# A vision tower on one core: head outputs by token, normalizations earlier in ScalarE's iteration, another order of the tail

### What is the reference?

```python
h = tok(x)                                  # two noisy linears, gate, W3, position code
# attention, on layernorm(h): q == k; v; 8 heads of 16 features; sequences of 64 tokens
score = -(qsq[..., :, None] + qsq[..., None, :] - 2.0 * dots)
attn = softmax(100.0 * score / (a * bmax + 1e-10), axis=-1)
out = einsum('bhts,bhsd->bhtd', attn, v)    # head outputs
h = h + out.reshape(b, t, 128) @ W_proj + b_proj
# experts, on layernorm(h)
sel = sigmoid(xt @ expert_sel.T)            # 32 experts
sel_val, sel_idx = top_k(sel, 2)
out = einsum('teh,te,ehv->tv', relu(einsum('td,edh->teh', xt, keys)), w, values)
h = h + out
```

### What does the change do?

Head outputs: v is kept by token (`v_tok`, the 128 tokens of a tile on the partitions) in place of the block-diagonal `vbd`. The head product is a matmul per sequence, 64 rows by 64 queries by 17 columns, twice as many as before, and its output has the tile's 128 tokens on the partitions. The projection is one 128x128 matmul per tile with one weight `wp`. ScalarE copies v with one instruction where it had two of 64 partitions.

Normalizations: in the loop, `ln1_apply` stands after the first two exponentials of an iteration, for group g+2, where it stood at the iteration's end, for group g+3. The additions of the projection's bias on GpSimd shift by one group.

Tail: on ScalarE the copy of the first expert chunk stands before the second normalization's root, and on VectorE and TensorE the routing of the last two groups stands later among the chunks. The key copies and the block-0 return positions (`d_pos_y(0)`) leave the last iteration of the loop. The combining of results begins after key copy 24, not 22.

```diff
-    COMBINE_AT = 22
+    COMBINE_AT = 24
...
             def e_v(g, q):
...
-                for b in range(2):
-                    r = slice(L * b, L * b + L)
-                    act.activation(
-                        vbd[r, g % 2, 2 * q:2 * q + 2, b, 0:HEADS * VW]
-                        .rearrange("p t (h v) -> p t h v", v=VW)[:, :, :, 0:HD],
-                        qv_half(g, q)[r, :, 1], ACT.Copy).then_inc(S["v_copied"], 1)
+                act.activation(v_tok[:, g % 2, 2 * q:2 * q + 2, :, 0:HD], qv_half(g, q)[:, :, 1], ACT.Copy)\
+                   .then_inc(S["v_copied"], 1)
...
                 e_exp(g, 0)
                 e_exp(g, 1)
+                if 1 <= g < GROUPS - 2:
+                    ln1_apply(g + 2)
                 if nxt:
                     e_sq(g + 1, 0)
...
                     e_bT(g + 1)
-                if g + 3 < GROUPS:
-                    ln1_apply(g + 3)
...
             for r in range(4):
                 e_exp(G, r)
+            f_xT(0)
             e_rstd2(G - 1)
-            f_xT(0)
             f_xT(1)
+            f_h(0)
+            e_oT(G)
             e_x2(G - 1)
-            f_h(0)
-            e_sel(G - 1)
-            e_oT(G)
             f_xT(2)
             f_h(1)
+            e_sel(G - 1)
+            e_rstd2(G)
...
-                if g == GROUPS - 2:
-                    key_copy(0)
-                    key_copy(1)
-                    d_pos_y(0)
...
             d_route(G - 2)
+            key_copy(0)
             d_ln2(G - 1)
-            d_ln2_apply(G - 1)
+            key_copy(1)
             d_o(G, 0)
             d_o(G, 1)
-            d_top(G - 1)
+            d_ln2_apply(G - 1)
             key_copy(2)
             d_ln2(G)
+            d_top(G - 1)
+            d_ln2_apply(G)
             d_route(G - 1)
-            d_ln2_apply(G)
             key_copy(3)
+            key_copy(4)
...
             d_top(G)
-            key_copy(4)
+            key_copy(5)
...
-            for n in range(8, CHUNKS):
+            for n in range(9, CHUNKS):
                 key_copy(n)
-                if n - 9 in range(1, BLOCKS):
+                if n - 9 in range(BLOCKS):
                     d_pos_y(n - 9)
...
             def t_o(g, p):
...
-                o_ps = banks[3 + 2 * p][:, 0:2 * HEADS * VW].rearrange("p (t b f v) -> p t b f v", t=GT, b=2, f=2)
-                for t in range(GT):
-                    for f in range(2):
-                        for k in range(2):
-                            v = VW * (4 * f + 2 * p + k)
-                            mm = pe.matmul(o_ps[L * k:L * k + L, t, :, f, :], probs[:, 2 * p + k, t, f, :],
-                                           vbd[:, g % 2, t, :, v:v + VW], start=True, stop=True)
+                o_ps = banks[3 + 2 * p][:, 0:2 * HEADS * VW].rearrange("p (t k f v) -> p t k f v", t=GT, k=2, f=2)
+                for t in range(GT):
+                    for k in range(2):
+                        for f in range(2):
+                            for b in range(2):
+                                r = slice(L * b, L * b + L)
+                                mm = pe.matmul(o_ps[r, t, k, f, :], probs[r, 2 * p + k, t, f, :],
+                                               v_tok[r, g % 2, t, 4 * f + 2 * p + k, :], start=True, stop=True)
...
             def t_y(g):
...
                 for t in range(GT):
-                    for k in range(2):
-                        for b in range(2):
-                            r = slice(L * b, L * b + L)
-                            c = P * t + L * k
-                            mm = pe.matmul(banks[bank_of(g)][r, D * t:D * t + D], oT[r, 0, c:c + L], wp2[r, k, :],
-                                           start=(k == 0), stop=(k == 1))
+                    mm = pe.matmul(banks[bank_of(g)][:, D * t:D * t + D], oT[:, 0, P * t:P * t + P], wp[:, :],
+                                   start=True, stop=True)
...
             t_o(G, 0)
             t_o(G, 1)
             f_tp(1)
+            f_m1(0)
+            t_ot(G)
             t_x2(G - 1)
-            f_m1(0)
-            t_l(G - 1)
-            t_ot(G)
             f_tp(2)
             f_m1(1)
             t_y(G)
+            t_l(G - 1)
             f_m2(0)
-            t_route(G - 1)
             f_tp(3)
             f_m1(2)
             f_m2(1)
-            t_x2(G)
+            t_route(G - 1)
             f_tp(4)
             f_m1(3)
-            t_l(G)
+            t_x2(G)
             f_m2(2)
             f_tp(5)
+            t_l(G)
+            f_m1(4)
+            f_m2(3)
...
-            f_m1(4)
-            f_m2(3)
-            if G - 1 in LAST:
-                t_row(LAST.index(G - 1))
-            t_route(G)
             f_tp(6)
             f_m1(5)
             f_m2(4)
             f_tp(7)
+            if G - 1 in LAST:
+                t_row(LAST.index(G - 1))
+            t_route(G)
             f_m1(6)
             f_m2(5)
```

More of the change, by code:

```diff
@@ L45, in vit_tower_kernel @@
             combine_after.append(max(at, combine_after[-1] + 1) if combine_after else at)
-    SU = tuple({4: 5, 8: 10, 12: 14, 16: 20}[bt] for bt in BT)
+    SU = tuple({4: 5, 8: 10, 12: 14, 16: 20, 20: 24}[bt] for bt in BT)
     ROUTE_BANK = (0,) * (GROUPS - 3) + (1, 3, 5)
@@ L49, in vit_tower_kernel @@
     VW = HD + 1
-    VROW = 3 * 2 * VW + 64
     assert L == 64 and D == 128 and HID == 128 and HALVES == 2
@@ L122, in vit_tower_kernel @@
         wqv = sb("wqv", [P, 2 * D])
-        wp2 = sb("wp2", [P, 2, D])
+        wp = sb("wp", [P, D])
         selT = sb("selT", [P, E])
@@ L142, in vit_tower_kernel @@
         probs = arena_a[:, 2 * 2 * GTOK:2 * 2 * GTOK + 4 * GTOK].rearrange("p (r t f j) -> p r t f j", r=4, t=GT, f=2)
-        arena_b = sb("arena_b", [P, 25 * GTOK + 96])
+        arena_b = sb("arena_b", [P, 19 * GTOK + 2 * GT * HEADS * VW])
         mish = arena_b[:, 0:2 * 4 * GTOK].rearrange("p (u k t) -> p u k t", u=2, k=4)
@@ L169, in vit_tower_kernel @@
         aT = part(2 * 2 * GTOK).rearrange("p (u f t) -> p u f t", u=2, f=2)
-        o_sb = part(2 * GTOK).rearrange("p (u t b j d) -> p u t b j d", u=2, t=GT, b=2, j=4)
-        vbd = part(2 * GT * 2 * VROW).rearrange("p (u t b v) -> p u t b v", u=2, t=GT, b=2)
+        o_sb = part(2 * GTOK).rearrange("p (u t x) -> p u t x", u=2, t=GT)
+        v_tok = part(2 * GT * HEADS * VW).rearrange("p (u t h v) -> p u t h v", u=2, t=GT, h=HEADS)
         x2T = part(2 * GTOK).rearrange("p (u t) -> p u t", u=2)
@@ L250, in _ @@
             sp.dma_start(selT[:, :], sel_t).then_inc(S["ld_attn"], 16)
-            for b in range(2):
-                sp.dma_start(wp2[L * b:L * b + L, :, :], w_out).then_inc(S["ld_attn"], 16)
+            for k in range(2):
+                sp.dma_start(wp[L * k:L * k + L, :], w_out[:, k, :]).then_inc(S["ld_attn"], 16)
             sp.dma_start(keys_sb[:, :, :], keys).then_inc(S["ld_exp"], 16)
@@ L335, in _ @@
                 .then_inc(S["tok_zero"], 1)
-            pool.memset(vbd.rearrange("p u t b v -> p (u t b v)"), 0.0).then_inc(S["s_bg"], 1)
-            for u in range(2):
-                for b in range(2):
-                    r = slice(L * b, L * b + L)
[L341 to L344, removed]
+            pool.memset(v_tok[:, :, :, :, HD:VW].rearrange("p u t h v -> p (u t h) v"), 1.0).then_inc(S["s_bg"], 1)
             for n in range(5):
@@ L351, in _ @@
             add_bproj(3)
-            add_bproj(4)
             def scatter(b, t, k):
@@ L373, in _ @@
                         scatter(block_of(t), t, k)
-                if g < 3:
-                    add_bproj(GROUPS - 3 + g)
+                if g < 4:
+                    add_bproj(GROUPS - 4 + g)
             for t in range(TILES):
@@ L463, in e_v @@
                 if g == 0 and q == 0:
-                    act.wait_ge(S["s_bg"], 5)
+                    act.wait_ge(S["s_bg"], 1)
                 if g >= 2:
                     act.wait_ge(S["heads_in_psum"], 2 * (g - 1))
-                for b in range(2):
-                    r = slice(L * b, L * b + L)
-                    act.activation(
-                        vbd[r, g % 2, 2 * q:2 * q + 2, b, 0:HEADS * VW]
-                        .rearrange("p t (h v) -> p t h v", v=VW)[:, :, :, 0:HD],
-                        qv_half(g, q)[r, :, 1], ACT.Copy).then_inc(S["v_copied"], 1)
+                act.activation(v_tok[:, g % 2, 2 * q:2 * q + 2, :, 0:HD], qv_half(g, q)[:, :, 1], ACT.Copy)\
+                   .then_inc(S["v_copied"], 1)
             def e_a(g):
@@ L638, in _ @@
             f_xT(3)
-            e_rstd2(G)
             f_h(2)
@@ L642, in _ @@
             store_chunk(1)
-            e_x2(G)
             f_xT(4)
             f_h(3)
-            e_sel(G)
+            e_x2(G)
             f_y(2)
@@ L649, in _ @@
             f_xT(5)
[L650 to L655, removed]
+            e_sel(G)
+            for n in range(4, CHUNKS):
                 f_h(n)
@@ L658, in _ @@
                 store_chunk(n - 1)
+                if n + 2 < CHUNKS:
```

(44 more changed lines are left out.)

### Where does the old version spend its time?

One profiled execution on the slowest core, in us unless ns is written; L12 is line 12 of the kernel. 1 busy time (PEld: TensorE's weight loads), 2 busy tenths in 40 slices (PEclk: granted clock), 3 DMA queues, 4 the chain that ended last, 5 costly groups with the idle time before them and its releaser, 6 DMA issues.

```text
span 307.8 us, 8656 instructions
## 1 busy us (share of the span) xinstructions
PE 224.2 (73%) x3004; PEld 190.4 (62%) x3004; DVE 185.8 (60%) x779; ACT 164.8 (54%) x355; POOL 150.7 (49%) x165
## 2 busy tenths in 40 slices
PE   1799997989999989998769859999999780000000
PEld 0245665878788778896758758999999770000000
DVE  3537988579987898789785754742245533322220
ACT  2177989777687668675615425677767550000000
POOL 5601521020456747572727274600377777777770
PEclk9999999999999999999997989999999997555555
DMA  5999950000001101011444554868899974333131
GB/s 163 351 381 401 332 151 0 4 3 2 2 28 50 43 30 53 30 54 45 140 116 126 147 153 133 249 179 227 217 253 268 287 201 132 90 87 85 51 85 43
DMA packets 56683, 41.49 MB, mean 135 GB/s; under 512 B 5568, under 2 KB 52288, under 8 KB 56384
## 3 DMA queue, kind: packets, MB, share of 16 engines
q1 hardware_dynamic: 35648, 24.15, 25.4%
q0 software_dynamic: 4096, 8.40, 9.4%
q10 hardware_dynamic: 16896, 8.39, 9.3%
HBM read 22.04 MB, written 18.87 MB: 133 GB/s over the span
## 4 chain that ended last, share of the span: by engine, by line
PE 39%; POOL 19%; DVE 17%; issue 10%; ACT 6%; DMA 4%; DVEq 1%; POOLq 0%; ACTq 0%
POOL arena_a L363 18%; PE bank L1120 9%; PE bank L1163 4%; PE bank L1421 4%; PE bank L1239 3%; PE bank L1440 3%; DMA y_rows<-arena_b 2%; PE bank L1225 2%; PE bank L1133 2%; PE bank L1265 2%; PE bank L1199 2%; DMA arena_a<-y_rows,pos_y 2%; PE bank L1409 2%; PE bank L1280 2%; ACT xn L423 1%
## 5 line engine op out<-in xcount | busy, mean ns | idle before, releaser
L357 POOL DMA_INDIRECT xg_rows<-xn,pos_u x64 | 62.2, 972 | 50.5 <-DVE pos_u L942 33.5
L363 POOL DMA_INDIRECT arena_a<-y_rows,pos_y x64 | 60.8, 950 | 40.6 <-DMA y_rows<-arena_b 21.4
L1066 DVE SCALAR_TENSOR_TENSOR h<-arena_a,topw,h 128x128 f32<-128x128 f32 x32 | 11.3, 354 | 46.9 <-DMA arena_a<-y_rows,pos_y 46.8
L1421 PE MATMUL bank<-arena_a,arena_b 128*128 128x128 f32 x256 | 35.9, 286 | 3.7 <-issue 3.6
L1440 PE MATMUL bank<-values_sb,arena_b 128*128 x256 | 35.0, 281 | 1.0 <-ACT arena_b L614 0.9
L1421 PEld LDWEIGHTS bank<-arena_a,arena_b 128*128 128x128 f32 x256 | 32.7, 200 | 4.6 <-issue 4.4
L987 DVE COPY arena_b<-keys_sb 128x128 f32 x128 | 21.7, 239 | 21.9 <-issue 11.7
L322 POOL TENSOR_TENSOR rstd<-veps,mhalf 128x4 f32<-128x4 f32 x8 | 8.3, 1038 | 51.9 <-DVE veps L758 51.9
L1440 PEld LDWEIGHTS bank<-values_sb,arena_b 128*128 128x128 f32 x256 | 32.0, 196 | 1.7 <-issue 1.6
L1120 PE MATMUL bank<-arena_a,wn_t 128*128 128x512 f32 x64 | 31.3, 640 | 2.3 <-DVE wn_t L696 2.3
L600 ACT ACTIVATE arena_a<-bank 128x512 f32<-128x512 f32 x32 | 19.1, 597 | 16.4 <-ACT arena_b L614 10.2
(11 more groups left out here) (158 smaller groups left out, 451.8 us busy)
## 6 DMA issues: line engine op xcount, KB each, us to landing
arena_a<-xg_rows SPq DMA_DIRECT2D x128, 64.0 KB
y_rows<-arena_b ACTq DMA_DIRECT2D x32, 256.0 KB
arena_a<-patches_t SPq DMA_DIRECT2D x8, 512.0 KB, 8.7
xg_rows<-zeros SPq DMA_DIRECT2D x16, 256.0 KB, 4.2
keys_sb<-keys_t SPq DMA_DIRECT2D x1, 2048.0 KB, 13.2
values_sb<-values_t SPq DMA_DIRECT2D x1, 2048.0 KB, 17.5
tokens_out<-arena_a SPq DMA_DIRECT2D x8, 256.0 KB, 2.6
xg_rows<-xn,pos_u POOLq DMA_INDIRECT x64, 2.2
```

Source lines behind the costliest of these rows:

```text
L357: pool.indirect_dma_start(xg_dram[b], bass.IndirectOffsetOnAxis(ap=pos_u[:, k, t:t + 1], axis=0), xn[:, t, :], None).then_inc(S[f"scat{b}" ...
L363: pool.indirect_dma_start(yg[:, t % YR, k, :], None, y_dram[block_of(t)], bass.IndirectOffsetOnAxis(ap=pos_y[:, k, t:t + 1], axis=0))\
L1421: mm = pe.matmul(banks[HID_BANK][:, P * t:P * t + P], keyc[:, n % KR, t], xgT[:, n % 2, P * t:P * t + P], start=True, stop=True)
```

### How fast was the old version?

| what | value |
|---|---|
| time, median of 3 runs (lowest to highest) | 310.12 us (309.79 to 310.8) |
| profiled execution: its time, span of its trace | 309.5 us, 307.8 us |
| TensorE matmul busy, of the span | 224.2 us, 73% |
| VectorE, ScalarE, GpSimd busy | 185.8, 164.8, 150.7 us |
| attention loop, 108 to 123 us: PE, DVE, ACT busy | 13.89, 13.47, 11.28 of 15.00 us |
| attention loop, 123 to 137 us: PE, DVE, ACT busy | 13.60, 11.14, 9.85 of 14.00 us |
| tail, 152 to 193 us: PE, DVE, ACT busy; granted clock | 31.61, 26.84, 16.96 of 41.00 us; 0.92 |
| experts, 193 to 216 us: PE busy | 23.00 of 23.00 us |
| after the experts, 254 to 307 us: PE busy | 0.00 of 53.00 us |
| the experts' key product (PE L1421), 256 matmuls | 35.9 us busy, 8 in 1.12 us on average |
| chain that ended last, largest line | POOL L363 (gathers), 18% |

### What happened to the run time?

New time over old: 1.0522, so slower.

| kernel | median, us (lowest to highest) | ratio to before, 95% interval |
|---|---|---|
| before | 310.23 (309.79 to 310.8) | 1 |
| after | 327.29 (324.81 to 339.86) | 1.0522 [1.0438, 1.0606] |

The change made the kernel 5.2% slower, about 16 us. The profiled execution of the changed kernel is its longest, 339.86 us (span 338.1), and ratios leave disturbed executions out, so they are not always the quotient of the medians. The profiled execution of the changed kernel has a mean granted clock of 0.829, its other executions 0.851 to 0.869; the profiled execution before has 0.908.

A forecast was written before the change was run, and what follows sets the result against it. GpSimd's gathers set the end, starting after chunk 15's store and so after TensorE's work, the attention loop's bound. Loop +5 us and tail -8 gave about -3.5: 306.5 us, range 299 to 312.

The forecast's parts named there:

- 5 us lost in the attention loop: Attention loop: about 1.1 us more TensorE work per group, less removed normalization waits; 0.5 to 0.9 us lost per iteration over seven.
- 8 us won in the tail: Tail: causes of TensorE's 3.47 and 3.11 us waits and half-speed matmuls after them go; 7 to 9 us of some 13.
- Its length: Attention loop, new head product: twice the matmuls on two tiles, about 2.1 us, 1.0 more, twice per group.
- Its row: Attention loop, profile row of the old head product: 32 matmuls on 128x64 tiles in 1.13 us, read as two tiles working together.
- the shorter projection: Attention loop: the projection becomes 8 matmuls of about 0.12 us and saves 1.0 us.
- a credit for the moved normalizations: Attention loop: normalizations ahead of the copy the projection waits for go, with 0.55 us idle there.
- the gathers set the end: Kernel end: GpSimd's 64 gathers, one every 1.25 us, start after expert chunk 15's store, which follows TensorE's work.

### Why was the prediction wrong?

Forecast was 306.5 us (299 to 312), a gain of about 3.5 us: 5 us lost in the attention loop, 8 us won in the tail. Measured were 327.29 us, 1.0522 [1.0438, 1.0606].

**The main cause is the new head product.** With head outputs and projection put back as they were, and all else of the change kept, the kernel took 1.0014 [0.9966, 1.0061] of the time before; with the head outputs alone changed it took 1.0661 [1.058, 1.0741]. The product costs in two ways: it is longer, and TensorE's clock falls around it.

**Its length was right.** The prediction's estimate was that a 64-column tile is occupied for about 66 ns whatever its rows, that the new product keeps two tiles at work, and so that it takes 2.1 us for 1.13. (Its row gives 71 ns when divided out, 1.13 us for 32 matmuls on two tiles; the chain of waits before has the same product at 59.52 us with 1.06 us, which gives 66.) No run shows how many tiles are at work together; what the runs show is the length of a product, 2.04 us at a clock of 1.00. It did not follow the rows of the weights: 896 matmuls with 64 columns of weights took 29.1 us with 128 rows and 34 columns streamed, and 29.0 us with 64 rows and 51 columns streamed. In the run with 51 columns per head matmul, the loop is 11.0 us longer than before (111.82 for 100.83 us): 13.2 us more for the head products (29.0 less 15.8), 5.6 less for the projection (8.1 for 13.7), 1.9 more for TensorE's other work, part of it at a clock of 0.50 (all of it from 130 to 132 us and from 150 to 152 us), and 1.5 of longer waits (8.7 us idle for 7.2). The length net of the shorter projection is thus 7.6 us, as the prediction had it: 1.1 us a group, 7.7 over seven. Little of such length vanishes in waits. With the old matmuls issued twice, 34 columns each, TensorE had 13.3 us more to do in the loop; the loop grew by 11.3 us and the kernel by 11.2, with the clock in the loop at 1.00. The prediction came from 7.7 down to 5 us by a credit for the moved normalizations, and that credit was not paid (below).

**The clock was not in the sum at all.** The step that failed is to carry the time of a head product, and of all that stands around it, at full clock. In the profiled execution the mean granted clock in the loop is 0.77, where it was 1.00 before. It fell to 0.50 five times, for 6.8, 17.1, 17.1, 10.2 and 10.2 us, with TensorE busy all the while. The first fall, at 62.0 us, came during the head product that began at 61.08; the others, at 75.7, 113.2, 150.8 and 171.3 us, came 0.1 to 0.5 us after the end of one. The next product in each of these four stretches took 3.60 us for 2.04, and the transposes behind it 1.11 or 1.12 us for 0.63. One edit ties this to the narrow stream, 17 columns a matmul: the same kernel, with as many head matmuls, weight loads and tiles, but 51 columns streamed in each where there are 17, ran at 1.00 in all 14 head products of the loop, had a mean clock of 0.97 in the loop, and took 1.0348 of the time before, for 1.0522. So about 5 us go with the narrow stream alone. The timed executions say the same without a profile: with 17 columns the mean granted clock is 0.829 to 0.869, and the higher it is, the shorter the time, from 339.86 us at 0.829 to 324.81 at 0.869; with 51 columns it is 0.897 to 0.904. The loops of the two profiled executions differ by more, 19.9 us (131.71 and 111.82), since the profiled execution after is its longest and has the lowest clock. Of the 16 us, then, about 5 go with the narrow stream, and 11 stay with 51 columns: 7.6 of length, 1.5 of waits, 1.9 of other work. This split is an estimate, since it sets the loop of one profiled execution beside timed ratios. What it is in the narrow stream that lowers the clock is not shown, and neither is how many columns would do: only 17 and 51 were tried on these half-height tiles.

The prediction took the low clock for something that follows a wait of TensorE, as in the tail before, where it fell behind waits of 3.47 and 3.11 us (0.50 from 163 to 165 us and from 183 to 186 us). No such wait stands ahead of the first two falls in the loop after: TensorE was busy for 2.00 of every 2.00 us from 53 to 95 us, and the clock fell at 62.0 and at 75.7. Nor did a wait of that size always bring a fall: with the head outputs put back, TensorE waited 3.10 us in the loop and the clock stayed at 1.00. So a busy row in the profile is no promise of full clock: here the row was full and the clock 0.50.

**The tail gave nothing back.** Expected were 8 us, out of TensorE's waits of 3.47 and 3.11 us and of the slow matmuls behind them. With only the normalizations and the tail order changed, the stretch from the last scores of the loop to the first gather took 64.94 us, before 64.49. TensorE's wait of 3.47 us for the first chunk's copy did go, and from the last scores up to 162 us TensorE did 6.41 us of work instead of 3.74. But the waits came back later: 2.00 and 2.06 us for copies of the experts' keys that stand on VectorE behind the routing and the top-2 search of the last groups, then 0.76 and 1.55 us for key copies behind the return positions, which had been moved out of the loop and into the chunks. TensorE's idle time in the tail was 8.5 us before (64.49 less 55.99) and 8.1 us then (64.94 less 56.84), and the mean granted clock was 0.95 in both. The step that failed is to count a wait as won because its cause moves: VectorE has nearly the same work to do in the same stretch (37.49 us busy for 36.86), and in the order of its program the key copies wait for whatever is put ahead of them.

**The moved normalizations gave nothing either.** They were to save the wait in front of each projection, 0.2 to 0.6 us a group. The waits of about 0.5 us in front of the projection are gone, as forecast, four of them. In the same run TensorE waits 3.10 us for VectorE's unit table where it waited 1.39, and 1.02 us for a routing sum where it waited 0.42: 2.3 us that eat the 2.1 us won. The loop stayed at 100.71 us for 100.83.

**What held:** the gathers set the end, one every 1.25 us before and after, and the time moved with the first of them, by 30.5 us in the profiled execution, whose span grew by 30.3.

### What carries over to other kernels?

Splitting a matmul along the rows of its weights into twice as many on half-height tiles halved nothing here: 64 matmuls of 64 rows took 2.04 us where 32 of 128 rows took 1.13, and a block of zeros in the moving operand was the cheaper form (310.63 us for 333.18 with the head outputs alone changed). Before making a TensorE-bound loop's matmuls narrower, read the granted clock by stretches: where it fell here although TensorE was busy (0.77 in the loop), streaming more columns in the same matmuls, 51 for 17, made the kernel faster without taking any work out (0.97 in the loop); it won about 5 us of 327, and the kernel before was still faster. A reordering that removes one wait is worth only what the engine behind it can spare; add up the idle time of the whole stretch, not of the one row.

### What did the runs show of the hardware that was not expected?

The granted clock of TensorE fell to 0.50 in five stretches of the loop, of 6.8 to 17.1 us, with its matmuls busy 2.00 of every 2.00 us. With 17 columns per head matmul the loop's mean clock was 0.77; with 51 columns in the same instructions it was 0.97, and the only falls followed waits of 1.56 and 3.41 us. A wait alone did not do it: with the old head product a wait of 3.10 us left the loop at 1.00. The 34 further columns cost nothing that can be seen: a head product took 2.07 us for 2.04.
